# Attention by pairs of units, scores on half the rows, values and sums in one matmul: a decoder layer on one core

## Chip, core and metric

One core of one Trainium2 chip. The metric is the device time of one execution in microseconds (us), in fp32 in and out.

## What is computed

A decoder layer over 32 batches of 128 tokens, 128 features, 16 heads of 8 features. Twice attention with residual and layer norm: SELF (causal, keys and values from x) and CROSS (keys and values from a context of 120 rows). Then a mixture of experts: top 2 of 8, FF 512, Gelu, and a third layer norm.

```python
x = _layernorm(x + _attn(x, x, x, sa_..., True), ln1_g, ln1_b)
x = _layernorm(x + _attn(x, encoder_output, encoder_output, ca_..., False), ln2_g, ln2_b)
x = _layernorm(x + _moe(x, router_w, router_b, e_w1, e_b1, e_w2, e_b2), ln3_g, ln3_b)
...
scores = jnp.einsum('bqhd,bkhd->bhqk', Q, Kp) / jnp.sqrt(jnp.float32(HD))
a = jax.nn.softmax(scores, axis=-1)
o = jnp.einsum('bhqk,bkhd->bqhd', a, V).reshape(Bq, Sq, Dm)
return o @ wo + bo
```

## The kernel before

The program has three blocks, one after the other: `attention`, `routing` of the late tiles, `experts`. The work of this case is in the first.

A unit is one batch of one kind (SELF or CROSS), 64 in all. A group is four batches of one kind, a half group two. Each unit has four quarters `u`, of four heads. Every engine runs its own list of instructions in order, and semaphores tie the lists together. The order is written out by hand in `stage(kind, g)` of each engine, called by `stages` (L373): SELF and CROSS groups alternate, the first and last stages are written out, those from 2 to G − 1 stand in a loop (`Fori`) whose waits compare semaphores with register values.

To hold fp32 precision with bf16 matmuls, queries and keys are split into three bf16 parts (ScalarE L715, L720, L723, L726, VectorE L808, L826, POOL L922), stored to DRAM with the copies that six products need (SP L476), and loaded back packed: `k_pack` holds two heads of six slots of eight features on 96 rows, `q_diag` the queries on the diagonal, each head of a pair in its own column block (SP L491, L495). Scores are computed twice. The natural ones (L562 and L564, queries by keys, after a matmul that writes the causal mask for SELF) go to `n_bank`, and VectorE takes the negated maximum of each row (L776). The maximum is split into three bf16 parts (`split_shift`, L749), turned (L515), copied (L688) and put by a DMA (L428) into three more rows per head of `q_diag`, beside rows of ones in `k_pack`. The transposed scores (L582, keys by queries, 256 columns for two heads) so come out shifted, in `t_bank`, and ScalarE takes the exp into `probs` (L700). For SELF, POOL sets what lies above the diagonal to zero (`affine_select`, L890). Both banks are two deep.

Values: 16 heads' matmuls in column groups of 32 (L621), written with `v_wide` for the values and again with `head_ones` for the sums of `probs`. VectorE takes the reciprocal of all 128x128 sums (L813) and multiplies (L815), TensorE applies `wo` (L629), VectorE adds the residual (L785) and takes the moments (L790, L792), POOL the deviation (L899, L901), VectorE normalises (L821). Projections stand between the quarters: source turned (L638, copied L708), keys (L650), queries (L654), values (L597, added to the bias by VectorE L798), x1 turned (L644, copied L711).

Tokens are routed in tiles of 128: `Router`. 24 of 32 tiles are routed within attention, and POOL scatters 14 of them there by indirect DMAs, two per tile (L272); the routing block scatters the other 10 and, once the late router has computed its slots (L247), the 8 late ones. Then the experts run, 39 blocks of 256 rows.

Of the kernel before, what the change touches and what calls it, by code (L numbers as in the profile page):

```python
# [17 lines left out]
NP = H // 2  # L18
SLOTS = 6
ROWS = 2 * SLOTS * HD  # L20
SHIFT = 3
# [20 lines left out]
EARLY_SCATTERED = 14  # L42
IDLE_UNITS = (0, 1, 7, 8, 9, 10)
EARLY_TILES = (G - 2) * GB


def before(kind, g):
    return (CROSS, g - 2) if kind == SELF else (SELF, g + 1)


def behind(kind, g):
    return (CROSS, g - 1) if kind == SELF else (SELF, g + 2)


def exists(g):
    return not isinstance(g, int) or 0 <= g < G


def last_before(kind, g):

    for _ in range(4):
        kind, g = before(kind, g)
        if exists(g):
            return kind, g
    return None


def two_batches_ago(kind, g, b):
    if b >= 2:
        return kind, g, b - 2  # L70
    p = last_before(kind, g)
    return None if p is None else (*p, b + 2)
# [8 lines left out]
def wait_apart(engine, sem, value, passed):  # L81


    if isinstance(value, int):
        return wait(engine, sem, value)
    engine.wait_ge(sem, value)
    engine.sem_inc(passed, 1)


class Router:  # L90
# [4 lines left out]
    def __init__(self, nc, sb, slot, sem, name, first, last, x2_all, tables, rows_dram, counts_before, stage,  # L95
# [18 lines left out]
        if after:  # L114
            for w, end in after.ENDS.items():
                self.base[w] = after.links if w == "step_done" else end * (after.groups if w in self.PER_GROUP else 1)
        self.links = 0
# [61 lines left out]
    def link(self, op):  # L179

        self.links += 1
        op.then_inc(self.sems["step_done"], 1)
        self.await_(self.nc.vector, "step_done", self.links)
# [92 lines left out]
def attention(nc, ctx, t, x2_all, banks, tables, rows_dram, counts_early, q_diag_self, second_rows, early_slot, keep_sem):  # L276
# [3 lines left out]
    sems = lambda n: [sem(f"{n}_self"), sem(f"{n}_cross")]  # L280
# [3 lines left out]
    bq, bk = both("bq", [D, 1]), both("bk", [D, 1])  # L284
    bv_rows = both("bv_rows", [128, D])
    bo_rows = both("bo_rows", [128, D])
    ln_g_rows, ln_b_rows = both("ln_g_rows", [128, D]), both("ln_b_rows", [128, D])
    res_rows = sb("res_rows", [128, D])
# [4 lines left out]
    head_ones = sb("head_ones", [128, 160])  # L293
    minus_half = sb("minus_half", [128, GB])

    xin = [sb("xin_self", [SQ, GB, D]), sb("xin_cross", [SK, GB, D])]
    src_t = [sb("src_t_self", [D, GB * SQ]), sb("src_t_cross", [D, GB * SK])]
    x1_t = sb("x1_t", [D, NT])
    q_res, k_res = sb("q_res", [D, NT]), sb("k_res", [D, NT])
    q_parts, k_parts = both("q_parts", [D, 3, NT], bf16), both("k_parts", [D, 3, NT], bf16)  # L300
    q_diag = [q_diag_self, sb("q_diag_cross", [128, NP, 2, NT], bf16)]
    k_pack = both("k_pack", [128, NP, NT], bf16)
    v_wide = both("v_wide", [128, GB, 4, 160])
    row_max = both("row_max", [SQ, GB, H])
    max_rest = sb("max_rest", [SQ, HB, H])
    max_parts = both("max_parts", [SQ, GB, 2, SHIFT, NP], bf16)
    max_t = both("max_t", [SHIFT * H, NT], bf16)
    probs = sb("probs", [128, 2, H, SQ])
    recip = sb("recip", [128, 2, SQ])
    heads_t = sb("heads_t", [128, 2, SQ])  # L310
    resid = both("resid", [SQ, GB, D])
    summed = both("summed", [SQ, GB, D])
    stats = both("stats", [SQ, GB, 6])
    mean_var = both("mean_var", [SQ, GB, 2])
    var_eps = both("var_eps", [SQ, GB])
    rstd = both("rstd", [SQ, GB])
    z = both("z", [SQ, GB, D])
    zg = both("zg", [SQ, GB, D])

# [3 lines left out]
    VALUES, SUMS, ROWS_OUT = slice(0, 128), slice(128, 256), slice(256, 384)  # L323

    q_dram = [nc.dram_tensor(f"q_dram{k}", (D, SLOTS, NT), bf16, kind="Internal").ap() for k in (SELF, CROSS)]
# [91 lines left out]
    def _(sp):  # L417
# [13 lines left out]
        def stage(kind, g):  # L431
# [7 lines left out]
            if exists(g):  # L439
                shift_rows(kind, g, 1)  # L440
# [946 lines left out]
```

## Time and profile before

| | us |
|---|---|
| Median of 3 runs (lowest, highest) | 816.01 (815.54, 817.13) |
| The profiled execution's own time | 813.92 |
| its span | 811.9 |
| TensorE busy in the span | 598.5 (74%) |
| VectorE | 493.9 (61%) |
| ScalarE | 300.6 (37%) |
| POOL | 356.6 (44%) |

Granted TensorE clock 0.893 of full speed in the mean of the span. Attention fills the span to about 548 us, routing follows to 614, and experts with the last layer norm the rest. A record of a TensorE instruction begins when it starts and its end is modelled, so records of matmuls that follow each other overlap: what a row of matmuls costs is read from one start to the next. PEld rows are weight loads. POOL and SP rows with a q are the queue that issues.

### The profile page before, as it was taken

The page shows a single profiled execution, that of the slowest core. Times are in us where ns is not written, and L with a number is a line of the kernel's source. Part 1 is how long each engine was busy: PE and PEld are TensorE (multiplying, and loading weights), DVE is VectorE, ACT ScalarE, POOL GpSimd, SP SyncE. Part 2 cuts the span into 40 slices and gives each one's busy share as a digit, 9 for nine tenths or more (in the row PEclk, how much of TensorE's full clock was granted, in tenths as well). Part 3 has the DMA queues.
Part 4 walks back from the last instruction along what each step waited for, and adds up shares of the span by engine and source line. Part 5 has one row for each costly group of instructions (what it writes and reads, how often), then busy time and mean ns, then how long its engine had stood idle before and what let it go on. Part 6 is the DMA issues. An engine that isn't in the chain of part 4 may idle for free. (4 is left out here: it accounts for less than half of the span.)

```text
span 811.9 us, 21219 instructions
## 1 busy us (share of the span) xinstructions
PE 598.5 (74%) x7350; PEld 461.4 (57%) x7403; DVE 493.9 (61%) x1298; ACT 300.6 (37%) x595; POOL 356.6 (44%) x421
## 2 busy tenths in 40 slices
PE   2677679879779779679779896672006999999782
PEld 0445457657557557557557774452005999999630
DVE  5545586787787687797787879844401444444355
ACT  2050354445344345344345446131003444444223
POOL 6060351451451351451451541876761455555545
PEclk9997899999999899999999999695557999999986
DMA  3625653563562553553662404215913454554262
GB/s 117 106 91 98 162 142 71 128 149 83 111 152 79 112 142 82 118 149 79 113 150 74 104 17 133 61 49 124 177 54 103 139 140 138 139 144 140 78 227 84
DMA packets 127370, 92.54 MB, mean 114 GB/s; under 512 B 25688, under 2 KB 116824, under 8 KB 127288
## 3 DMA queue, kind: packets, MB, share of 16 engines
q1 hardware_dynamic: 122744, 81.95, 42.4%
q0 software_dynamic: 4544, 9.38, 3.7%
q8 instruction: 65, 1.06, 0.6%
q14 instruction: 17, 0.14, 0.1%
HBM read 52.27 MB, written 38.24 MB: 111 GB/s over the span
## 5 line engine op out<-in xcount | busy, mean ns | idle before, releaser
L700 ACT ACTIVATE probs<-bank 128x512 f32<-128x512 f32 (+1 forms) x256 | 150.5, 595 | 187.9 <-PE bank L582 185.9
L890 POOL TENSOR_SCALAR_AFFINE_SELECT probs<-probs 128x512 f32<-128x512 f32 x128 | 80.0, 636 | 136.0 <-ACT probs L700 135.7
L776 DVE TENSOR_REDUCE row_max_self<-bank 128x4 f32<-128x512 f32 x128 | 86.6, 687 | 76.0 <-PE bank L564 75.3
L1316 POOL DMA_INDIRECT result_dram<-result,where x78 | 74.7, 958 | 83.6 <-DVE result L1261 59.8
L1225 ACT ACTIVATE hidden<-bank,b_all 128x256 f32<-128x256 f32 x156 | 64.8, 470 | 76.7 <-PE bank L1179 76.0
L776 DVE TENSOR_REDUCE row_max_cross<-bank 128x4 f32<-128x480 f32 x128 | 80.7, 651 | 19.2 <-PE bank L564 17.6
L564 PE MATMUL bank<-k_pack_self,q_diag_self 96*128 96x128 bf16 x512 | 55.7, 237 | 32.7 <-DMA q_diag_self<-q_dram 28.1
L1189 PEld LDWEIGHTS bank<-w_all,hidden 128*128 128x128 f32 x624 | 75.6, 192 | 2.0
L1189 PE MATMUL bank<-w_all,hidden 128*128 x624 | 75.8, 275 | 0.0
L1179 PE MATMUL bank<-x_t,w 128*128 128x256 f32 x312 | 75.7, 387 | 0.0
L621 PE MATMUL bank<-probs,head_ones 128*32 128x128 f32 (+1 forms) x2048 | 70.7, 280 | 0.0
L813 DVE RECIPROCAL recip<-bank 128x128 f32<-128x128 f32 x64 | 60.7, 948 | 11.1 <-PE bank L621 11.1
L564 PE MATMUL bank<-k_pack_cross,q_diag_cross 96*128 96x120 bf16 x512 | 50.7, 225 | 16.4 <-DMA q_diag_cross<-q_dram 9.2
L1179 PEld LDWEIGHTS bank<-x_t,w 128*128 128x128 f32 x312 | 57.5, 195 | 6.5
L621 PEld LDWEIGHTS bank<-probs,head_ones 128*32 128x32 f32 (+1 forms) x2048 | 53.3, 111 | 12.9 <-issue 12.6
L564 PEld LDWEIGHTS bank<-k_pack_self,q_diag_self 96*128 96x128 bf16 x512 | 44.1, 106 | 25.0 <-issue 11.2
L582 PE MATMUL bank<-q_diag_cross,k_pack_cross 128*120 128x256 bf16 x256 | 53.4, 295 | 4.2 <-ACT probs L700 2.6
L564 PEld LDWEIGHTS bank<-k_pack_cross,q_diag_cross 96*128 96x128 bf16 x512 | 36.0, 102 | 36.0 <-issue 14.7
L582 PE MATMUL bank<-q_diag_self,k_pack_self 128*128 128x256 bf16 x256 | 51.3, 283 | 4.1 <-DMA q_diag_self<-max_t_self 3.7
L562 PE MATMUL bank<-mask,ident_b 128*128 128x512 bf16 x76 | 32.6, 429 | 27.0 <-DMA q_diag_self<-q_dram 13.0
L562 PEld LDWEIGHTS bank<-mask,ident_b 128*128 128x128 bf16 x128 | 13.3, 104 | 67.9 <-issue 54.1
L1169 PE MATMUL bank<-ident,x_rows 128*128 128x128 f32 x78 | 15.8, 286 | 47.8 <-DMA x_rows<-rows_dram 47.8
(261 smaller groups left out, 1048.7 us busy)
## 6 DMA issues: line engine op xcount, KB each, us to landing
w<-in_L_xattn_e_w SPq DMA_DIRECT2D x39, 256.0 KB, 2.6
k_pack_self<-k_dram SPq DMA_DIRECT2D x16, 384.0 KB, 5.2
q_diag_self<-q_dram SPq DMA_DIRECT2D x32, 192.0 KB, 6.3
q_diag_cross<-q_dram SPq DMA_DIRECT2D x32, 192.0 KB, 5.7
k_pack_cross<-k_dram SPq DMA_DIRECT2D x16, 360.0 KB, 5.0
x_rows<-rows_dram SPq DMA_DIRECT2D x39, 130.0 KB
q_dram<-q_parts_self SPq DMA_DIRECT2D x16, 256.0 KB, 2.5
q_dram<-q_parts_cross SPq DMA_DIRECT2D x16, 256.0 KB, 2.5
```

The source lines that it names most:

```text
L562: nc.tensor.matmul(bank[:], ident_b[:], mask[:].rearrange("p h k -> p (h k)"), start=True, stop=False)
L564: mm = nc.tensor.matmul(bank[:, i * keys:(i + 1) * keys], q_diag[k_][0:ROWS, 2 * u + i // 2, i % 2, b_ * SQ:(b_ + 1) * SQ], k_pack[k_][0:R ...
L582: mm = nc.tensor.matmul(t_bank[u % 2][0:KEYS[kind], i * 256:(i + 1) * 256].rearrange("p (c q) -> p c q", c=2), k_pack[kind][:, a, b * KEYS ...
L621: mm = nc.tensor.matmul(o_bank[b_ % 2][32 * j:32 * j + 32, VALUES if u == 1 else SUMS], lhs, probs[0:keys, b_ % 2, 4 * j + c], start=c == ...
L700: nc.scalar.activation(probs[0:keys, b % 2, 4 * u:4 * u + 4].rearrange("p h q -> p (h q)"), t_bank[u % 2][0:keys, :], ACT.Exp, scale=SCORE ...
L776: nc.vector.tensor_reduce(row_max[k_][:, b_, 4 * u:4 * u + 4], n_bank[u % 2][:, 0:4 * keys].rearrange("p (h k) -> p h k", h=4), AX.X, ALU. ...
L813: nc.vector.reciprocal(recip[:, b_ % 2], o_bank[b_ % 2][:, SUMS]).then_inc(recip_done[k_], 1)
L890: nc.gpsimd.affine_select(out=p, in_=p, compare_op=ALU.is_ge, fill=0.0, base=0, pattern=[[0, 4], [1, SQ]], channel_multiplier=-1).then_inc ...
L1179: nc.tensor.matmul(hb[2 * i + c // 2][:, c % 2 * BLK:(c % 2 + 1) * BLK], w1[i][:, c * 128:(c + 1) * 128], xt[i][:], start=True, stop=True) ...
L1189: mm = nc.tensor.matmul(yb[i][:, a * D:(a + 1) * D], hid[i][:, c, a * 128:(a + 1) * 128], w2[:, bass.ds(e, 1), c, :].rearrange("p a d -> p ...
L1225: nc.scalar.activation(hid[i][:, c, :], hb[2 * i + c // 2][:, c % 2 * BLK:(c % 2 + 1) * BLK], ACT.Gelu, bias=b1[:, bass.ds(e, 1), c]).then ...
L1316: nc.gpsimd.indirect_dma_start(result_dram, bass.IndirectOffsetOnAxis(ap=where[r][:, a:a + 1], axis=0), res[r][:, a, :], None).then_inc(pl ...
```

## The change

Attention is rewritten; routing loses its early scatters; the experts stay.

- The order is a list of units: 14 SELF, then two CROSS and two SELF in turn, then CROSS. Each engine goes through slots −10 to 69, without a loop. In slot n stand the natural scores of unit n + 4, the transposed scores and exps of unit n, values of n − 1, heads and output of n − 2, residual and moments of n − 3.
- `q_pack` and `k_pack` hold two heads on opposite halves of the rows, eight rows per pair of head and feature place: six slots, and in the last two rows of each half the shift, now in two parts instead of three. There is no diagonal. Natural scores use 62 rows, transposed ones 64; in a quarter four of the one are issued in turn with four of the other, on opposite halves. Packs lie in a ring of five half groups.
- Three parts are stored instead of six copies; six DMAs for keys and six for queries per half group fill the slots, each into 16 partitions eight apart.
- `v_ext` holds a head's values and a one, so a single run of 16 matmuls gives values and sums. ScalarE copies them, TensorE turns them to rows of queries, VectorE takes a reciprocal of 16 columns and multiplies, TensorE turns the heads back. The bias of the values is folded into the residual.
- From VectorE to ScalarE: normalising, copy of values. From VectorE to POOL: the split of the shift.
- 12 tiles are routed and scattered in slots 41 to 59, 8 more in 57 to 63, 12 stay for the routing block.

```diff
-ROWS = 2 * SLOTS * HD
-SHIFT = 3
+PITCH = 8
+HALF = 64
+ROWS = HALF - 2
+SHIFT = 2
...
+AHEAD = 14
+LEAD = 4
+RING = 5
+
+def unit_order():
+    selfs, crosses = [(SELF, b) for b in range(B)], [(CROSS, b) for b in range(B)]
+    order = selfs[:AHEAD]
+    for i in range(0, B, 2):
+        order += crosses[i:i + 2] + selfs[AHEAD + i:AHEAD + i + 2]
+    return order
...
+TURN_AT = {group: OPENS[group] - 10 for group in GROUPS}
+KEY_AT = {group: OPENS[group] - 8 for group in GROUPS}
+QUERY_AT = {(kind, g): OPENS[kind, g] - 7 if kind == SELF else max(OPENS[kind, g] - 7, CLOSES[SELF, g] + 5) for kind, g in GROUPS}
+PACK_AT = {h: max(QUERY_AT[kind, g] + 1, 2 * h - 2 * RING + 2) for h, (kind, g, _) in enumerate(HALF_GROUPS)}
...
+NAT_SIDE = (0, 1, 0, 1)
+PROB_SIDE = (1, 0, 1, 0)
...
+        def store_keys(i, kind, part, ready):
+            sp.wait_ge(ready, i + 1)
+            sp.dma_start(k_dram[i][:, part], k_parts[i % 2][:, part, 0:GB * KEYS[kind]]).then_inc(k_stored[i % 2], 16)
...
+        def pack(h):
...
+            if h >= RING:
+                sp.wait_ge(t_done, 8 * (h - RING + 1))
...
+            sp.wait_ge(k_stored[i % 2], 16 * PARTS * (i // 2 + 1))
+            for s in range(SLOTS):
+                sp.dma_start(k_pack[s:128:PITCH, r, :, 0:HB * keys],
+                             k_dram[i].rearrange("(a c) s t -> c a s t", a=NP)[:, :, K_PARTS[s], cols(keys)]).then_inc(packed[r], 16)
+            sp.wait_ge(q_stored[i % 2], 16 * PARTS * (i // 2 + 1))
+            for s in range(SLOTS):
+                sp.dma_start(q_pack[s:128:PITCH, r],
+                             q_dram[i].rearrange("(a c) s t -> c a s t", a=NP)[:, :, Q_PARTS[s], cols(SQ)]).then_inc(packed[r], 16)
...
+        def scores(n, u):
+            m = n + LEAD
+            nat, main = scored(n), opened(n)
+            if nat:
...
+                if j_n == 0 and u == 0:
+                    pe.wait_ge(packed[r_n], 16 * 2 * SLOTS * (m // 2 // RING + 1))
+                wait(pe, max_done, 4 * m + u - 1)
+                bank = n_bank[u % 2]
+                if kind_n == SELF:
+                    nc.tensor.matmul(bank[:], ident_b[:], mask[:].rearrange("p h k -> p (h k)"), start=True, stop=False)
+            if main:
...
+                if j == 0 and u == 0:
+                    pe.wait_ge(shifted[r], 32 * (n // 2 // RING + 1))
+                wait(pe, exp_done, 4 * n + u - 1)
+            for i in range(4):
+                if nat:
+                    r0, a = HALF * NAT_SIDE[u], 4 * (u // 2) + i
+                    mm = nc.tensor.matmul(bank[:, i * keys_n:(i + 1) * keys_n], q_pack[r0:r0 + ROWS, r_n, a, j_n * SQ:(j_n + 1) * SQ],
+                                          k_pack[r0:r0 + ROWS, r_n, a, j_n * keys_n:(j_n + 1) * keys_n],
+                                          start=kind_n == CROSS, stop=kind_n == CROSS or i == 3)
...
+                if main:
+                    r0, a = HALF * PROB_SIDE[u], 4 * (u // 2) + i
+                    mm = nc.tensor.matmul(t_bank[u % 2][0:keys, i * SQ:(i + 1) * SQ], k_pack[r0:r0 + HALF, r, a, j * keys:(j + 1) * keys],
+                                          q_pack[r0:r0 + HALF, r, a, j * SQ:(j + 1) * SQ], start=True, stop=True)
...
+        def weighted_values(k):
...
+            for side in range(2):
+                for c in range(2):
+                    for j in range(4):
+                        head = 8 * side + 2 * j + c
+                        flat = v_ext[kind][0:keys, b % GB].rearrange("p h w -> p (h w)")
+                        at = 32 * head + 16 * (1 - c)
+                        mm = nc.tensor.matmul(o_bank[k % 2][32 * j:32 * j + 32, SQ * side:SQ * (side + 1)], flat[:, at:at + 32],
+                                              probs[0:keys, k % 2, PROB_SLOT[head]], start=c == 0, stop=c == 1)
...
+        def turn_rows(k):
...
+            for side in range(2):
+                mm = nc.tensor.transpose(o_bank[k % 2][:, 256 + 128 * side:384 + 128 * side], values[:, k % 2, side], ident[:])
...
+        def turn_heads(k):
...
+            nc.tensor.transpose(o_bank[k % 2][:, TURNED], heads[:, k % 2], ident[:]).then_inc(heads_turned, 1)
...
+        def copy_values(i, kind, g):
...
+            nc.scalar.activation(v_ext[kind][0:keys, :, :, 16:24].rearrange("p b h i -> p (b h) i"),
+                                 m0[0:keys, :].rearrange("p (b h i) -> p (b h) i", b=GB, i=HD), ACT.Copy).then_inc(v_copied, 1)
...
+        def copy_rows(k):
...
+            nc.scalar.activation(values[:, k % 2].rearrange("p s q -> p (s q)"), o_bank[k % 2][:, 0:256], ACT.Copy).then_inc(o_copied, 1)
...
+        def copy_heads(k):
...
+            nc.scalar.activation(heads_t[:, k % 2], o_bank[k % 2][:, TURNED], ACT.Copy).then_inc(heads_copied, 1)
...
+            for j in rows:
+                op = nc.scalar.activation(x2_all[:, GB * g + j, :], summed[kind][g % 2][:, j], ACT.Identity, bias=offset[l % 2][:, j:j + 1],
+                                          scale=rstd[l % 2][:, j:j + 1])
...
+        def normalised_heads(k):
...
+            rows = o_bank[k % 2][:, 256:512].rearrange("p (h w) -> p h w", w=16)
+            v.reciprocal(recip[:, k % 2], rows[:, :, HD]).then_inc(recip_done, 1)
+            v.tensor_tensor(heads[:, k % 2].rearrange("p (h i) -> p h i", i=HD), rows[:, :, 0:HD],
+                            recip[:, k % 2].unsqueeze(2).to_broadcast([SQ, H, HD]), ALU.mult).then_inc(heads_done, 1)
...
-            early.scatter(range(EARLY_SCATTERED, EARLY_TILES))
             router.scatter(range(LATE_TILES))
```

## Rows read from the trace of the kernel before

**Rows 1.** Stretch 112:480: busy of PE, PEld, DVE, ACT, POOL; PEclk; DMA share; GB/s.
```profile
112.00:480.00 368.00, 302.79 (x4808) 226.40 (x4854) 281.75 (x660) 159.24 (x288) 140.54 (x177) 0.95 0.48 111
```

**Rows 2.** The same stretch, for the exps of L700 alone: ScalarE busy (instructions).
```profile
112.00:480.00 368.00, 116.11 (x197) 0.95 0.48 111
```

**Rows 3.** Who waited for whom in 112:480: us in total, times, longest.
```profile
ACT probs L700 <- PE bank L582: 150.8, 101, 5.1
...
PEld bank L562 <- issue: 38.8, 34, 4.4
PE bank L564 <- DMA q_diag_self<-q_dram: 25.4, 6, 4.6
```

**Rows 4.** TensorE in order of time: start, us, instructions [idle before].
```profile
205.74 0.39 PE L562 MATMUL bank<-mask,ident_b 128*128 128x512 bf16 x1 [2.92 <-issue]
...
210.04 0.38 PE L562 MATMUL bank<-mask,ident_b 128*128 128x512 bf16 x1
210.26 0.39 PE L564 MATMUL bank<-k_pack_self,q_diag_self 96*128 96x128 bf16 x4
210.48 0.38 PE L582 MATMUL bank<-q_diag_self,k_pack_self 128*128 128x256 bf16 x2
210.80 1.08 PE L621 MATMUL bank<-probs,head_ones 120*32 120x128 f32 x32
...
218.53 0.60 PE L638 MATMUL bank<-ident,xin_self 128*128 128x128 f32 x4
```

**Rows 5.** Groups of instructions: busy, mean ns of one, idle before.
```profile
L700 ACT ACTIVATE probs<-bank 128x512 f32<-128x512 f32 (+1 forms) x256 | 150.5, 595 | 187.9 <-PE bank L582 185.9
...
L890 POOL TENSOR_SCALAR_AFFINE_SELECT probs<-probs 128x512 f32<-128x512 f32 x128 | 80.0, 636 | 136.0 <-ACT probs L700 135.7
...
L813 DVE RECIPROCAL recip<-bank 128x128 f32<-128x128 f32 x64 | 60.7, 948 | 11.1 <-PE bank L621 11.1
...
L815 DVE TENSOR_TENSOR heads_t<-bank,recip 128x128 f32<-128x128 f32 x64 | 18.7, 292 | 2.2
...
L1235 ACT ACTIVATE f_z<-bank,f_nb,f_rs 128x128 f32<-128x128 f32 x32 | 12.0, 456 | 28.9 <-DVE f_nb L1292 28.9
...
L688 ACT ACTIVATE max_t_self<-bank 48x256 bf16<-48x256 bf16 x16 | 6.0, 372 | 27.0 <-PE bank L515 27.0
```

**Rows 6.** SP's packing and shift DMAs by source line: issue ns min/median/max.
```profile
L491 SPq DMA_DIRECT2D k_pack_cross<-k_dram x16: 320/324/1273, 88.4 to 503.1; - x16
...
L495 SPq DMA_DIRECT2D q_diag_self<-q_dram x32: 311/472/1732, 19.8 to 421.6; - x32
L495 SPq DMA_DIRECT2D q_diag_cross<-q_dram x32: 313/533/1469, 90.0 to 504.1; - x32
...
DMA to landing us min/median/max: 3.6/5.9/8.0
...
L428 SPq DMA_DIRECT2D q_diag_self<-max_t_self x32: 698/744/951, 35.8 to 457.5; - x32
```

**Rows 7.** TensorE's first natural and first transposed scores, in order of time.
```profile
25.04 0.58 PE L562 MATMUL bank<-mask,ident_b 128*128 128x512 bf16 x1 [12.99 <-DMA q_diag_self<-q_dram]
...
38.86 0.39 PE L582 MATMUL bank<-q_diag_self,k_pack_self 128*128 128x256 bf16 x2 [1.34 <-DMA q_diag_self<-max_t_self]
```

**Rows 8.** End of attention and the routing stage, in order of time.
```profile
541.37 0.60 ACT L700 ACTIVATE probs<-bank 120x512 f32<-120x512 f32 x1 [0.77 <-PE bank L582]
...
547.12 0.18 DVE L792 BATCH_NORM_AGGREGATE mean_var_cross<-stats_cross 128x2 f32<-128x6 f32 x1
...
570.94 0.41 DVE L247 CAST late_slot<-late_slot_f 128x16 int32<-128x16 f32 x1
...
549.66 0.25 POOL L899 TENSOR_SCALAR var_eps_cross<-mean_var_cross 128x4 f32<-128x4 f32 x1
...
560.11 1.10 POOL L272 DMA_INDIRECT rows_dram<-q_diag_self,early_slot  x1 [0.19 <-issue]
...
604.49 0.96 POOL L272 DMA_INDIRECT rows_dram<-rb_rows,late_slot  x1 [0.30 <-issue]
```

More of the change, by code:

```diff
@@ L468, in _ @@
-        KEY, QUERY = (k_parts, k_dram, k_stored), (q_parts, q_dram, q_stored)
-        def store(kind, n, what, part, ready, slots):
-            parts, dram, stored = what
-            wait(sp, ready[kind], n + 1)
-            cols = GB * KEYS[kind] if what is KEY else NT
-            copies = len(range(SLOTS)[slots])
-            sp.dma_start(dram[kind][:, slots, :],
-                         parts[kind][:, part, 0:cols].unsqueeze(1).to_broadcast([D, copies, cols])).then_inc(stored[kind], 16)
@@ L498, in _ @@
-        stages(sp, stage)
-        for kind in (SELF, CROSS):
-            sp.wait_ge(k_stored[kind], 16 * 3 * G)
-            sp.wait_ge(q_stored[kind], 16 * 4 * G)
+                load_x(2)
+                load_context(0)
+            for i, kind, g in groups_at(TURN_AT, n + 3):
+                if kind == SELF and g > 2:
+                    load_x(g)
+                if kind == CROSS and g > 0:
+                    load_context(g)
+            for h in range(UNITS // 2):
+                if PACK_AT[h] == n:
+                    pack(h)
@@ L679, in _, with claim, turn_source @@
-        stages(pe, stage)
+        free = {0: (), 1: ()}
+        def claim(m):
+            for signal, value in free[m]:
+                pe.wait_ge(signal, value)
+        def turn_source(i, kind, g):
+            claim(0)
+            keys = KEYS[kind]
+            if kind == SELF:
+                pe.wait_ge(x_in[g], 16)
+            else:
+                pe.wait_ge(c_in[g % 2], 16 * (g // 2 + 1))
+            for j in range(GB):
+                src = x2_all[:, GB * g + j, :] if kind == SELF else ctx_in[g % 2][:, j, :]
+                mm = nc.tensor.transpose(m0[:, j * keys:(j + 1) * keys], src, ident[0:keys, 0:keys])
+            mm.then_inc(src_done, 1)
+            free[0] = ((src_copied, i + 1),)
@@ new lines, in weighted_values @@
+        def weighted_values(k):
+            kind, b = ORDER[k]
+            keys = KEYS[kind]
+            if kind == SELF:
+                pe.wait_ge(select_done, 4 * self_units(k + 1))
+            else:
+                pe.wait_ge(exp_done, 4 * k + 4)
+            if b % GB == 0:
+                pe.wait_ge(v_copied, GROUP_INDEX[kind, b // GB] + 1)
+            wait(pe, sum_done, k - 1)
+            for side in range(2):
+                for c in range(2):
+                    for j in range(4):
[4 more added lines that the diff above has]
+                                              probs[0:keys, k % 2, PROB_SLOT[head]], start=c == 0, stop=c == 1)
+            mm.then_inc(pv_done, 1)
```

1139 lines of the change are left out of this document (598 added, 541 removed).

## The prediction

> **What bounds the kernel now.** I read the stretches first. From 112 to 480 us, where attention runs at its steady rate, TensorE is busy 302.79 of 368 us (82%), VectorE 281.75 (77%), ScalarE 159.24 (43%) and the DMA engines 48% [rows 1]. The exps counted alone give the rate: 197 in 368 us, four to a unit (one batch of one kind), so 49.25 units at 7.47 us [rows 2]. Per unit TensorE is busy 6.15 us, VectorE 5.72, ScalarE 3.23. The waits say how these engines hold each other [rows 3]: ScalarE waits 150.8 us for the transposed scores of L582, and TensorE sits before the mask of L562 for 38.8 us of "issue", up to 4.4 at a time, and 25.4 us for packed queries. So TensorE sets the pace, in order, and loses part of its idle time to the loop and to packing. One such issue gap, 2.92 us, stands in the timeline [rows 4]. A gain must come from fewer TensorE columns per unit, and it lasts until another engine is as full.
>
> **TensorE, per unit.** (a) Values and sums: 32 records of L621, from 210.80 on, take 1.08 us [rows 4], and a unit now has two such runs. The change keeps one: −1.05. (b) Added: two transposes of values and one of heads. Four 128-column float32 transposes (L638) take 0.60 us, 0.15 each [rows 4]: +0.45. (c) Scores: four L564 matmuls start at 210.26 and are done with by 210.48, so 0.22 us a quarter, and the two 256-column matmuls of L582 hold as many columns, again 0.22. The change makes them four and four of 128 columns on opposite 64-row halves. The trace shows no row halves. The nearest rows are the 32-column groups of L621, on four column strips: 32 float32 records of 128 columns in 1.08 us, 0.03 each, where the L638 records of the same width on the whole array take 0.15 [rows 4]; strips run side by side. Bounds: −0.88 per unit (four quarters fully side by side) to 0. I take −0.88. (d) The mask stays on 128 rows, between score matmuls on 64, so a SELF unit changes array shape 8 more times. From L582 to L621, the one change of shape in the rows, 0.32 us pass where 0.22 of work stands [rows 4]: 0.10 each, 0.8 per SELF unit, 0.4 on average; bounds 0 to 0.17 each, what L564's record of 0.39 us hangs over its 0.22. Sum: 6.15 − 1.05 + 0.45 − 0.88 + 0.40 = 5.07.
>
> The Trainium skill (TensorEngine Tiling (Array Packing), Key Properties) says that changing the tiling mode drains TensorE, while tiles within a mode work independently. The 0.10 us row agrees; by a full drain at the bound of 0.17 the sum would be 5.35.
>
> **ScalarE, per unit.** Four exps, 0.595 each [rows 5], stay: 2.38. Six copies of 512 columns per group of four units (source, two parts of keys and of queries, and now the values), priced as an exp: 3.57, 0.89 each unit. The x1 copy, for SELF groups only: 0.07. Shift copy, 0.372 per two units [rows 5]: 0.19. New: values and sums, 128x256, between 0.372 (256 columns, L688) and 0.595, taken 0.40; heads, 128x128, between 0 and 0.456, taken 0.35; normalising moved here from VectorE, 0.456 as L1235 [rows 5]. Sum 4.74. ScalarE goes from slack to second.
>
> **VectorE, per unit.** The reciprocal falls from 128 columns (0.948 us, L813) to 16, between 0 and 0.948, taken 0.25, since an eighth of the width leaves 0.12 and a fixed part: −0.70. Normalising and the copy of values leave it, one 128x128 operation each, at least 0.29 each as L815 [rows 5]: −0.58. The shift's split leaves too (not priced). Sum 4.44.
>
> **POOL.** A SELF unit's four selects cost 2.5 (0.636, L890) [rows 5]. In the first 14 units, all SELF, it also splits shifts; later pairs give it free slots. Hidden while a slot lasts over 5 us. The adds, scatters and thirds only change place.
>
> **SP.** This is the queue that gets more. Now a half group is packed by 3 DMAs, then by 12 of a sixth part each, so 24 per four units; bytes packed stay, bytes stored halve. An issue of L491 takes 0.324 us in the median, one of L495 0.472 to 0.533 but up to 1.73; the two shift DMAs of each half group cost 0.744 each [rows 6]. Issues of 16 partitions stand in no row, so 0.32 to 1.73 bound them; I take 0.5, as L495. Then 24 x 0.5 + 4 x 0.744 + 7 others x 0.5 = 18.5 us per four units, in the 23.3 that the slots below give. It fits. But the last part of a group's queries leaves POOL about 1.3 slots (7.6 us) ahead of the first score that needs it, and six issues (3 us), a landing of 5.9 us in the median [rows 6] and the store ahead of them take longer: TensorE waits some 3 us in each group. It waits for packed queries now too, 25.4 us in 49 units [rows 3], and that stays in the efficiency below.
>
> **From engine to rate.** TensorE's 82% includes 38.8 us of issue before L562, some of it at the loop's turn; the new code has no loop. With 302.79 of 329 its share would be 92%. But three engines at 4.4 to 5.1 us wait for each other more often than two, so I take 87%, between: 5.07 / 0.87 = 5.83 us per unit, against 7.47.
>
> **The sum, against the profiled execution (813.92 us, span 811.9; the median of the runs is 816.01, 2.1 above).** Today the first score matmul starts at 25.04, the first transposed scores at 38.86 [rows 7], the last exp at 541.37 [rows 8]. After: slot 0 also needs the natural scores of unit 4, whose group is projected in slots −4 and −3 and whose 12 first packs must land. Bounds 39, nothing lost, and 53, if the 13.8 us between these two rows pass once more while TensorE waits; I take 45. Then 60 slots at 5.83: 350. The last 4 have no natural scores: ScalarE alone, 2.38 + 0.40 + 0.35 + 0.46 = 3.6 each, 14. Last exp ends at 409 instead of 541.97: −133. Behind it POOL today finishes scatters before it may do the last deviation, at 549.66, though the moments, at 547.12, take under 0.2 [rows 8]; those scatters are earlier now: −2.4. Routing: 36 scatters of 1.26 us now run in one row from 560.11 to 605.45 [rows 8]. After, 12 late tiles instead of 8 and no early ones left: 24 scatters (30.3) that can begin only when the late slots are known, now 571.35 (L247) [rows 8], 11 us after the first scatter, and some 3 later with three groups of four tiles. 14 + 30 against 45: 1 us less, counted as nothing. The experts aren't touched. 813.9 − 133 − 2.4 = 678.5, and as a median 681.
>
> **Rivals.**
> *TensorE stays the bound, with no side-by-side work.* Then it holds 5.07 + 0.88 = 5.95 us per unit, 6.8 at 87%: 60 x 6.8 = 408, 58 more: 739. For it: no row shows row halves, and the mask stands between them. Against: the column strips.
> *The array drains in full at each change of shape.* By the 0.17 us bound TensorE holds 5.35, 6.15 us at 87%: 60 x 0.32 is 19 more, 700. For it: the gap of 0.32 us in [rows 4]; against, only 0.10 of that is the change. The page on tiling, cited above, states this rule.
> *The pipeline closes up.* The new order is unrolled, four units ahead, and leaves each engine slack: ScalarE's and TensorE's 4.7 to 5.1 at 95%, 5.2 us. 60 x 5.2 is 38 less: 643. Against: 77% and 82% now, with buffers two deep as before.
> *SP becomes the bound and the kernel is slower.* Packing is 24 issues in order, with shifts behind them that the transposed scores wait for. With p the mean issue, four units need 6.5 + 24p. No gain is left when a slot is 8.08 us (135.4 us over 60 slots more than 5.83), that is p = 1.08. At p = 1.3, 37.7 us per four units, 9.4 each: 60 x 9.4 is 214 more than forecast, 895. For it: issues up to 1.73, and 16-partition destinations that no row shows. Against: medians of 0.32 to 0.53, and DMA engines with the same bytes to pack and fewer to store.
> *Nothing changes* would need 8.08 us per unit by chance.
>
> **Chances.** Forecast 0.50 (its own range 655 to 710), full drains 0.08, TensorE without side-by-side work 0.20, closed pipeline 0.14, slower 0.07, same 0.01 (0.2% is about what this measurement can tell from no change). Faster is the sum of the first four, 0.92. The range goes from the closed pipeline, 640, to TensorE without side-by-side work and the late end of the start, 750 (739 and 8 of start); it takes in the bounds of drains and start, and leaves out the slower case and the far ends.
>
> **What would show it.** Right: exps at 5.6 to 6.1 us per unit in the middle; a score quarter of eight matmuls within 0.25 to 0.3 us, with starts on both halves interleaved; L621's run once per unit; ScalarE near 80% busy; VectorE near 75%; pack issues near 0.5 us; scatters in the routing stage 24. Wrong: score quarters of 0.44 us and TensorE over 90%; SP busy without gap and TensorE waiting for packed queries in each group over 5 us; a mask that stands alone with 0.2 us either side; or a first transposed score after 53 us.

## The result, and the profile after

The changed kernel takes 848.72 us (median of 4 runs, 848.21 to 850.72) against 815.77 of the kernel before on the same chip: a ratio of 1.041, 95% interval 1.038 to 1.044. It is slower. The prediction said 681.0, with a range of 640 to 750 and a chance of 0.92 for faster. Here and below, runs more than 1.5% above the fastest of the same kernel (two of the four of e9, and two of the kernel before beside it) stand outside the medians.

Here is the stretch from 112 to 480 us that [rows 1] show for before, with the same columns:

```profile
112.00:480.00 368.00, 250.41 (x3417) 168.00 (x3413) 180.38 (x463) 186.54 (x415) 152.72 (x243) 0.84 0.30 81
```

These are TensorE's waits in the whole span for packed queries and for ScalarE's copy of values (us in total, times, longest):

```profile
PE bank L589 <- DMA q_pack<-q_dram: 59.9, 8, 12.9
PE bank L580 <- DMA q_pack<-q_dram: 52.2, 8, 13.8
PE bank L625 <- ACT values L777: 41.9, 43, 9.3
```

In the stretch from 112 to 480 no engine is full: TensorE 68%, VectorE 49%, ScalarE 51%, DMA 30%. Instead, over the whole span, TensorE stands 112.1 us before packed queries, 16 times, as many as there are groups; 13.8 of it is at the very first scores, which waited 12.99 before too [rows 7]. The other 15 took 98.3, 6.6 each. In 112:480 alone it is 68.6 us, 11 times, where [rows 3] had 25.4 for SELF. A second row of before has 4.1 for CROSS, which the prediction did not count:

```profile
PE bank L564 <- DMA q_diag_cross<-q_dram: 4.1, 3, 2.5
```

The granted clock in that stretch fell from 0.95 to 0.84. The exps of slots 17 to 43, counted as in [rows 2], give the rate (the second line has the engines in the same stretch):

```profile
199.10:419.30 220.20, 63.48 (x108) 0.84 0.30 82
...
199.10:419.30 220.20, 152.71 (x2091) 103.12 (x2090) 105.24 (x260) 110.52 (x245) 81.50 (x135) 0.84 0.30 82
```

108 exps are 27 units at 8.16 us, against 7.47 before and 5.83 forecast. One opening of a group shows where they go. On TensorE, in order of time (a quarter, another change, then the wait):

```profile
262.92 0.38 PE L580 MATMUL bank<-mask,ident_b 128*128 128x512 bf16 x1
263.23 0.23 PE L589 MATMUL bank<-k_pack,q_pack 62*128 62x128 bf16 x1
263.23 0.23 PE L596 MATMUL bank<-q_pack,k_pack 64*128 64x128 bf16 x1
...
263.41 0.22 PE L589 MATMUL bank<-k_pack,q_pack 62*128 62x128 bf16 x1
263.41 0.22 PE L596 MATMUL bank<-q_pack,k_pack 64*128 64x128 bf16 x1
263.56 0.39 PE L580 MATMUL bank<-mask,ident_b 128*128 128x512 bf16 x1
...
267.87 0.39 PE L634 MATMUL bank<-wo_cross,heads_t 128*128 128x128 f32 x2
275.76 0.28 PE L589 MATMUL bank<-k_pack,q_pack 62*128 62x120 bf16 x1 [7.51 <-DMA q_pack<-q_dram]
```

The same time on SP, whose rows are DMA issues:

```profile
255.57 8.54 SPq L443 DMA_DIRECT2D q_dram<-q_parts  x3
264.15 1.37 SPq L468 DMA_DIRECT2D q_pack<-max_t  x2
265.62 4.61 SPq L457 DMA_DIRECT2D k_pack<-k_dram  x6
270.26 3.82 SPq L461 DMA_DIRECT2D q_pack<-q_dram  x6
274.19 4.06 SPq L457 DMA_DIRECT2D k_pack<-k_dram  x6
```

And on POOL, in the same view, the last part of those queries:

```profile
262.60 1.16 POOL L1039 TENSOR_TENSOR q_parts<-q_res,q_parts 128x512 bf16<-128x512 f32 x1
```

POOL is done at 263.76, and only then can SP issue the third store, until 264.1. Behind it SP issues in order two shifts, six packs of keys and six of queries. The last of these issues starts at 273.5, and its data land 2.2 us after that start (the median of all is 2.3). From POOL's end to TensorE's start is 12.0 us. TensorE was ready for these queries at 268.25, 4.5 us after POOL. The difference is the wait of 7.51. The other openings vary in their lead, from -0.7 to 8.8 us. Over the 15 behind the first, POOL's end is 11.6 us ahead of TensorE's start in the mean (10.5 to 13.7) and the lead is 5.1, which leaves 6.6. TensorE then comes back at half its clock (windows; columns as in [rows 1]):

```profile
262.00:268.00 6.00, 4.91 (x77) 3.07 (x77) 4.24 (x11) 3.77 (x10) 4.21 (x6) 1.00 0.13 38
268.00:275.70 7.70, 0.25 (x3) 0.06 (x1) 0.55 (x2) 0.03 (x1) 1.04 (x3) 0.71 0.40 94
275.70:279.70 4.00, 3.73 (x56) 3.03 (x58) 1.62 (x4) 1.09 (x2) 0.00 (x0) 0.50 0.33 94
279.70:285.00 5.30, 4.43 (x49) 3.40 (x50) 3.02 (x8) 3.38 (x8) 0.00 (x0) 0.51 0.44 124
```

Before the wait it ran at 1.00 (2.4 GHz), behind it at 0.50 (1.2 GHz) for over nine microseconds; then it was at 1.00 again. At this opening the loss so goes on behind the end of the wait. In the 27 units TensorE was busy 5.66 us each (152.71 / 27).

SP's issues (ns min, median, max), which answer to [rows 6], and the landing of the packs, counted from the start of an issue:

```profile
L461 SPq DMA_DIRECT2D q_pack<-q_dram x192: 561/600/2097, 22.1 to 530.7; - x192
L468 SPq DMA_DIRECT2D q_pack<-max_t x64: 610/655/781, 42.6 to 556.9; - x64
L457 SPq DMA_DIRECT2D k_pack<-k_dram x192: 532/600/1798, 18.2 to 525.3; - x192
...
DMA to landing us min/median/max: 2.2/2.3/3.8
```

Where the difference to the forecast sits, by the starts of the exps and the ends of the last exp and the last scatter (us; e13 is the fastest kernel of the experiments, in its profiled execution of 725.26):

| | forecast | after | e13 |
|---|---|---|---|
| to the first exp | 45 | 55.3 | 51.3 |
| 60 slots | 350 | 496.8 | 385.4 |
| last four, to the end of the last exp | 14 | 24.7 | 17.9 |
| to the end of the last scatter | 61 | 66.8 | 63.9 |
| the rest of the span | 206.5 | 205.4 | 205.0 |
| span | 677 | 849.0 | 723.5 |

The start is the same wait: TensorE meets the second group's queries at

```profile
54.02 0.61 PE L580 MATMUL bank<-mask,ident_b 128*128 128x512 bf16 x1 [8.43 <-DMA q_pack<-q_dram]
```

and the last four units are held up by POOL's scatters, which stand in its order ahead of a deviation whose moments were ready at 566.00:

```profile
570.76 0.97 POOL L295 DMA_INDIRECT rows_dram<-second_rows,second_slot  x1 [0.31 <-issue]
571.80 0.24 POOL L1045 TENSOR_SCALAR var_eps<-mean_var 128x4 f32<-128x4 f32 x1
...
573.79 0.88 ACT L788 ACTIVATE x_all<-summed_cross,offset,rstd 128x128 f32<-128x128 f32 x2 [7.38 <-POOL offset L1050]
...
574.57 0.57 ACT L765 ACTIVATE probs<-bank 120x512 f32<-120x512 f32 x1
...
575.82 0.26 ACT L782 ACTIVATE heads_t<-bank 128x128 f32<-128x128 f32 x1
575.98 0.37 ACT L777 ACTIVATE values<-bank 128x256 f32<-128x256 f32 x1
576.24 0.59 ACT L765 ACTIVATE probs<-bank 120x512 f32<-120x512 f32 x1
```

ScalarE waits 7.38 us before the normalising, and the last exps stand behind that.

### The profile page after: what moved, and what is told of

Same layout as the page of the kernel before. It is cut to its first block and busy times, and to the rows that moved or that the text cites. A ratio compares the mean times of both kernels' runs of the same rounds, so it can differ in the third digit from the quotient of the medians.

```text
span 849.0 us, 18245 instructions
## 1 busy us (share of the span) xinstructions
PE 563.0 (66%) x6064; PEld 409.7 (48%) x6065; DVE 376.5 (44%) x1088; ACT 357.1 (42%) x805; POOL 377.7 (44%) x522
## 5 line engine op out<-in xcount | busy, mean ns | idle before, releaser
L873 DVE TENSOR_REDUCE row_max<-bank 128x4 f32<-128x512 f32 (+1 forms) x256 | 170.9, 669 | 260.4 <-PE bank L589 259.7
L589 PE MATMUL bank<-k_pack,q_pack 62*128 62x120 bf16 (+1 forms) x1024 | 109.1, 240 | 59.9 <-DMA q_pack<-q_dram 59.9
L589 PEld LDWEIGHTS bank<-k_pack,q_pack 62*128 62x128 bf16 x1024 | 67.1, 105 | 127.6 <-DMA q_pack<-q_dram 61.4
L596 PE MATMUL bank<-q_pack,k_pack 64*120 64x128 bf16 (+1 forms) x1024 | 107.4, 246 | 0.0
L596 PEld LDWEIGHTS bank<-q_pack,k_pack 64*120 64x120 bf16 (+1 forms) x1024 | 71.0, 129 | 1.5 <-ACT probs L765 0.6
L625 PE MATMUL bank<-ident,values 128*128 128x128 f32 x128 | 30.3, 321 | 41.9 <-ACT values L777 41.9
L618 PE MATMUL bank<-probs,v_ext_cross 120*32 120x128 f32 x1024 | 45.2, 332 | 10.3 <-DVE summed_self L893 6.2
L618 PE MATMUL bank<-probs,v_ext_self 128*32 128x128 f32 x1024 | 41.1, 310 | 15.7 <-DVE summed_cross L893 6.4
L618 PEld LDWEIGHTS bank<-probs,v_ext_cross 120*32 120x32 f32 x1024 | 34.7, 132 | 17.1 <-ACT probs L765 13.6
L618 PEld LDWEIGHTS bank<-probs,v_ext_self 128*32 128x32 f32 x1024 | 31.4, 123 | 21.6 <-issue 13.6
```

Of the source, the lines that this page charges most:

```text
L589: mm = nc.tensor.matmul(bank[:, i * keys_n:(i + 1) * keys_n], q_pack[r0:r0 + ROWS, r_n, a, j_n * SQ:(j_n + 1) * SQ], k_pack[r0:r0 + ROWS, ...
L596: mm = nc.tensor.matmul(t_bank[u % 2][0:keys, i * SQ:(i + 1) * SQ], k_pack[r0:r0 + HALF, r, a, j * keys:(j + 1) * keys], q_pack[r0:r0 + HA ...
L618: mm = nc.tensor.matmul(o_bank[k % 2][32 * j:32 * j + 32, SQ * side:SQ * (side + 1)], flat[:, at:at + 32], probs[0:keys, k % 2, PROB_SLOT[ ...
L625: mm = nc.tensor.transpose(o_bank[k % 2][:, 256 + 128 * side:384 + 128 * side], values[:, k % 2, side], ident[:])
L873: v.tensor_reduce(row_max[:, h % 2, j, NAT_SIDE[u], 4 * (u // 2):4 * (u // 2) + 4], n_bank[u % 2][:, 0:4 * keys].rearrange("p (h k) -> p h ...
```

## The experiments

There are three theories. A: what TensorE waits for at an opening is the chain on SP behind the last query store, and the lead (the time from POOL's end to the point where TensorE is ready) is too short for it. B: the engines' waits for each other set the rate, and the wait for packed queries only stands where they would wait otherwise. C: SP is full by the sum of its issues. Each ratio is to the kernel before, run beside it.

**e1, fewer packs** (4 issues per half group instead of 12; four of the six slots of keys and of queries are left out, so the scores keep the queries' first part with the keys' first and second).

```diff
-            for s in range(SLOTS):
+            for s in (0, 3):
```

> Leaves out four of the six slots of every pack (keys and queries), so scores are computed from the first part of each only; every engine's instructions stay, SP issues 4 packs per half group instead of 12. Theory A (the in-order chain on SP behind the last store of a group's queries sets when its first score can start: shift DMAs 1.4 us, 12 packs at 0.62, landing 2.3): 5 us less in each of 16 groups, TensorE's 112 us of waiting for packed queries falls under 35, time 750 to 785. Theory B (the engines' hand-overs set the rate, and TensorE's wait for packs only stands where they would otherwise wait for each other): over 820. Theory C (SP is full as a queue, by its total of issues): also 750 to 785, told from A by the next two.

Measured 761.8 us (759.1 to 764.5), ratio 0.933 (0.928 to 0.938); waits for packed queries 33.3 us instead of 112.1. Eight issues fewer per half group took 87 us off. That is as A and C both have it.

**e2, keys packed ahead of the query stores.**

```diff
+KEY_PACK_AT = {h: max(KEY_AT[kind, g] + 2, 2 * h - 2 * RING + 2) for h, (kind, g, _) in enumerate(HALF_GROUPS)}
...
-        def pack(h):
+        def pack_keys(h):
```

> SP packs a half group's keys as soon as they are stored, ahead of the group's query stores; same DMAs, same number. A: the chain behind the queries loses six issues (3.8 us) per group, 40 to 60 us less, 790 to 810. B: 840 to 855. C: no change, 840 to 855, since SP has as much to issue.

Measured 859.1 us (858.0 to 860.2), ratio 1.052 (1.048 to 1.056): a miss for every theory. SP now issues in bursts:

```profile
262.60 8.07 SPq L458 DMA_DIRECT2D k_pack<-k_dram  x12
270.72 1.57 SPq L444 DMA_DIRECT2D q_dram<-q_parts  x3
272.35 1.37 SPq L474 DMA_DIRECT2D q_pack<-max_t  x2
273.76 8.63 SPq L467 DMA_DIRECT2D q_pack<-q_dram  x12
```

Twelve packs of keys now stand ahead of the stores. At this opening POOL was done at 269.67, and TensorE started at 280.28: 10.6 us, 1.4 less than in the change. Over all openings TensorE waited 123.1 us, once 21.2. Moving the issues within the queue doesn't take them off it. The loss stands at the start: the first two openings waited 21.2 and 12.7 us (13.8 and 8.4 in the change), and the first exp came at 65.6 us instead of 55.3. Slots 17 to 43 took 211.4 us against 220.2, so there the sign was A's, though 8.8 us over 27 slots are far less than it had forecast.

**e3, the lead two slots longer.**

```diff
-TURN_AT = {group: OPENS[group] - 10 for group in GROUPS}
+TURN_AT = {group: OPENS[group] - 12 for group in GROUPS}
...
-    src_t = [sb(f"src_t{i}", [D, NT]) for i in range(3)]
+    src_t = [sb(f"src_t{i}", [D, NT]) for i in range(4)]
```

(keys and queries likewise). In this kernel the group that opens at 52 projects its keys into the bank in which the first router's logits lie, so those logits, and with them the output, are others.

> Source, keys and queries of each group are made two slots earlier (a fourth source buffer for it), same DMAs. A: two slots are 13 us, more than nearly every wait for packed queries (5 to 14 us), so these fall under 20 us in total and the time to 745 to 775. B: over 820. C: 830 to 850, the queue would be late by its total all the same.

Measured 764.5 us (762.5 to 765.5), ratio 0.935 (0.932 to 0.938), with every issue and byte as in the change. So theory C falls: the queue had room, 24 x 0.600 + 4 x 0.655 and some 4 for the rest are 21 us per four units of 32.6. Waits for packed queries were 30.2 us, more than the 20 that A had allowed; three openings still wait 8.8 to 11.3.

**e5, one DMA per pack.** Six copies are stored again, and the fill of the last two rows with them; each pack is one DMA of 128 partitions.

```diff
-            for s in range(SLOTS):
-                sp.dma_start(q_pack[s:128:PITCH, r],
-                             q_dram[i].rearrange("(a c) s t -> c a s t", a=NP)[:, :, Q_PARTS[s], cols(SQ)]).then_inc(packed[r], 16)
+            sp.dma_start(q_pack[:, r],
+                         q_dram[i].rearrange("(a c) s t -> (c s) a t", a=NP)[:, :, cols(SQ)]).then_inc(packed[r], 16)
```

> Six copies are stored again (with broadcast, as before the change) and two pad slots of ones and zeros are filled once per group, so keys and queries of a half group are packed by one DMA of 128 partitions each: 2 issues instead of 12, bytes packed up by a third. Rows, matmuls and all other engines as in the changed kernel. A: the chain behind the queries falls by 6 us, against a landing some 3 us later: 760 to 790. B: over 820. C: 750 to 775.

Measured 790.3 us (786.5 to 794.3), ratio 0.969 (0.964 to 0.974), at the upper edge of A's 760 to 790; waits 61.7 us. Ten of the twelve issues are gone, but a pack of queries of 512 KB lands in 5.9 us in the median instead of 2.3, and 108 MB move instead of 80.

**e7, the longer lead before slot 50 only** (from here on the routers' banks are left alone).

```diff
+EARLIER = {group: 2 if OPENS[group] < 50 else 0 for group in GROUPS}
```

> The lead of two more slots, but only for groups that open before slot 50; the last groups keep the lead of the change. Theory A (TensorE waits at a group's opening for the chain on SP behind the last query store, some 12 us, and a lead of 7 slots is too short for it): nearly all of the gain of the run with the longer lead everywhere (848.7 to 764.5) stays, since twelve openings of sixteen keep it; each opening left alone costs up to 7 us more. 765 to 785 us, waits for packed queries below 60 us in the whole span. Theory B (the engines hold each other whatever the lead): above 800.

Measured 764.6 us (762.8 to 770.4), ratio 0.948 (0.939 to 0.958). The kernel before ran from 801.8 to 811.4 beside it, so its ratio is less sure, and e7 to e10 are compared with each other. Waits 40.8 us. The median is that of e3 and the gain kept, as A has it, with the router's logits as they should be. Slots 17 to 43, first all busy times, then the exps alone:

```profile
172.40:337.40 165.00, 135.73 (x2087) 91.24 (x2086) 104.64 (x260) 109.71 (x245) 80.70 (x133) 0.96 0.37 105
...
172.40:337.40 165.00, 63.42 (x108) 0.96 0.37 105
```

27 units at 6.11 us, TensorE busy 5.03 of them (forecast 5.07), ScalarE 4.06 (4.74), VectorE 3.88 (4.44), at a clock of 0.96.

**e8, one DMA per pack and the lead.**

> One DMA of 128 partitions per pack (six copies are stored, and the fill of the last rows with them) and the longer lead for groups that open before slot 50. Theory A: the two cures act on one chain, so their gains (58 us for one DMA per pack, some 80 for the lead) do not add. With both the chain is covered almost everywhere and TensorE waits for packed queries less than 25 us in the whole span: 735 to 765 us, median slot 6.1 us. Theory C (SP is full by its total of issues, and the lead only moved the work): both add, 700 to 720.

Measured 749.7 us (745.5 to 751.0), ratio 0.926 (0.918 to 0.934); waits 29.9 us, where A had under 25. The 15 us below e7 lie outside the steady slots, which stay at 6.11. The gains of 58 and 84 us don't add, as A says.

**e9, both scores on the same half** (to e7).

```diff
-PROB_SIDE = (1, 0, 1, 0)
+PROB_SIDE = (0, 1, 0, 1)
```

> The longer lead for groups that open before slot 50, and natural and transposed scores of a quarter on the same 64-row half, so that no two matmuls run side by side. The same instructions and bytes. By the forecast's own term side-by-side work is worth 0.88 us of TensorE per unit: a quarter of eight matmuls then takes 0.44 us from first to last instead of 0.22, and where TensorE sets the pace 60 x 0.88 / 0.8 = 66 us more, 830 us. If TensorE at 79% leaves room for it, between 10 and 45 us more, 775 to 810. If the halves did not run side by side at all: no change against the kernel with the same lead.

Measured 803.5 us in two runs (798.5 and 808.4), 39 more than e7: the case in which TensorE has some room (775 to 810). This is one quarter, TensorE in order of time:

```profile
259.87 0.23 PE L590 MATMUL bank<-k_pack,q_pack 62*128 62x128 bf16 x1
259.94 0.22 PE L597 MATMUL bank<-q_pack,k_pack 64*128 64x128 bf16 x1
260.00 0.22 PE L590 MATMUL bank<-k_pack,q_pack 62*128 62x128 bf16 x1
...
260.23 0.22 PE L590 MATMUL bank<-k_pack,q_pack 62*128 62x128 bf16 x1
260.29 0.22 PE L597 MATMUL bank<-q_pack,k_pack 64*128 64x128 bf16 x1
```

The windows view of its slots 17 to 43:

```profile
188.90:370.30 181.40, 160.11 (x2087) 115.06 (x2086) 106.84 (x265) 110.34 (x244) 81.18 (x133) 0.93 0.34 94
```

Now the eight start one by one, 0.42 us from first to last, where those at 263.23 to 263.41 above start in pairs, 0.18 apart. TensorE is busy 5.93 us per unit against 5.03: 0.90 more, where the forecast had 0.88. Not all of it need be the halves, as the clock was 0.93 against 0.96. Between the change and e7 0.12 of clock went with 0.63 us per unit, so 0.03 may stand for some 0.16 (an estimate from these two rows). The slot grew by 0.61.

**e10, no mask in the maxima** (to e7; leaves the mask out of the natural scores).

```diff
-                if kind_n == SELF:
-                    nc.tensor.matmul(bank[:], ident_b[:], mask[:].rearrange("p h k -> p (h k)"), start=True, stop=False)
...
-                                          start=kind_n == CROSS, stop=kind_n == CROSS or i == 3)
+                                          start=True, stop=True)
```

> The longer lead for groups that open before slot 50, and the matmul that writes the causal mask ahead of the natural scores of SELF left out (the row maxima are then taken over all keys; POOL still zeroes the probabilities above the diagonal). 128 matmuls of 512 columns on 128 rows go, and with them the change of shape either side. The forecast had 0.22 us for a mask and 0.10 for each of two changes of shape. Where TensorE sets the pace that is 0.42 x 128 = 54 us of TensorE, some 45 to 60 us less; if the change of shape costs nothing beyond its own work, 28 us or less; if TensorE does not set the pace (waits on ScalarE's and VectorE's copies do), under 15 us less.

Measured 758.0 us (754.6 to 760.4), 7 less than e7. The third expectation holds for the whole, yet the steady slot did fall, from 6.11 to 5.83 us, TensorE's busy time per unit from 5.03 to 4.45. That is 7.6 us in slots 17 to 43, which is also what all 60 slots gained between the two profiled executions (407.4 us against 415.0); the others gained nothing in sum. The waits for packed queries are no reason for that, 40.1 us here and 40.8 in e7. TensorE's waits for the copy of values (51.2 against 44.6) and for the shift rows (7.8 against 3.2) are longer; why was not tried.

**e11, five tiles' scatters behind attention** (to e8).

```diff
-                if 60 <= n < 64 and u in (1, 3):
+                if 60 <= n < 62 and u in (1, 3) and 2 * (n - 60) + u // 2 < 3:
...
+            early.scatter(range(3, 8))
             router.scatter(range(LATE_TILES))
```

> One DMA per pack and the longer lead (749.7 us), and five of the eight tiles that POOL scattered in slots 60 to 63 move to the routing block, ahead of the late tiles. Theory: in POOL's order those scatters stood ahead of the deviation of a closed group (in the profile of the change the last of them before it ends at 571.7, while its moments were ready at 566.0), ScalarE's normalising waits behind that, and the last unit's exps behind ScalarE. With them gone the last exps come some 6 us sooner, and ten scatters of 1.27 us stand in the 18 us in which POOL waited for the late slots: 740 to 745 us. Rival: the end of attention is set by something else, and the time stays at 747 to 751.

Measured 742.3 us (740.5 to 746.4), ratio 0.907 (0.904 to 0.911), 7 less than e8, as expected. The last exp started at 473.1 instead of 477.5: the last four units took 17.5 us instead of 24.7, and what stands ahead of them was 3 us longer. The kernel before took some 811 us beside e8 and 816.9 beside e11 to e14, so these stages of the profiled executions say more here than the two medians.

**e12, a longer lead for the last groups** (to e11).

```diff
-EARLIER = {group: 2 if OPENS[group] < 50 else 0 for group in GROUPS}
-TURN_AT = {group: OPENS[group] - 10 - EARLIER[group] for group in GROUPS}
+EARLIER = {group: 1 if OPENS[group] == 52 else 2 for group in GROUPS}
+TURN_AT = {group: OPENS[group] - 10 - EARLIER[group] // 2 * 2 for group in GROUPS}
```

> The kernel before this one in the list (one DMA per pack, longer lead, scatters behind), and the lead is given to the last three groups too (two slots more for those that open at 56 and 60, one for that at 52). The waits for packed queries left behind slot 40 were 11 us in three openings: if they are what TensorE loses, 5 to 10 us less than that kernel, 732 to 738. If the long slots there come from the router's work and the lower granted clock (0.80 against 0.95 before), under 3 us less.

Measured 745.3 us (741.7 to 746.3), ratio 0.911 (0.907 to 0.915): no gain, the intervals overlap. Waits fell from 31.0 to 26.4 us, but slots 44 to 59 stay long (120.4 us against 117.4), as the expectation's second case has it.

**e13, values copied ahead of the third exp** (to e12).

```diff
+                if u == 2 and opened(n - 1):
+                    copy_rows(n - 1)
                 if opened(n):
                     exp(n, u)
...
-                    if opened(n - 1):
-                        copy_rows(n - 1)
```

> As the kernel before it in the list, and ScalarE copies a unit's values and sums ahead of the third exp instead of behind it. Theory B (the engines' hand-overs are what keeps the steady slots at 6.2 us instead of 5.83): TensorE's wait for that copy, 15.1 us in 28 steady units, falls to a few us, the steady slot falls by some 0.3 us, and 60 slots give 10 to 18 us. Rival: TensorE would wait for the next thing in line instead (the sum of the residual, the exps), and the time falls by under 5 us.

Measured 730.4 us (725.3 to 733.0), ratio 0.895 (0.891 to 0.898). 15 us less than e12, and the fastest of all. Its steady slots, first the exps, then all busy times:

```profile
163.10:320.50 157.40, 62.97 (x108) 0.98 0.66 188
...
163.10:320.50 157.40, 131.21 (x2068) 90.70 (x2088) 103.14 (x262) 112.88 (x246) 80.97 (x134) 0.98 0.66 188
```

27 units at 5.83 us, against 6.19 in e12. ScalarE now does the waiting (the first line is of e12, the second of e13). What is left of TensorE's wait for the copy is 4.2 us:

```profile
PE bank L640 <- ACT values L792: 37.7, 41, 2.2
...
ACT values L792 <- PE bank L633: 53.2, 51, 3.6
```

**e14, the scatters of slots 48 to 59 behind attention too** (to e11).

```diff
-                if 48 <= n < 48 + FIRST_TILES and u == 2:
-                    first_router.scatter([n - 48])
...
+            early.prior.scatter(range(12))
```

> As the first kernel of this list (scatters behind), and the 24 scatters of slots 48 to 59 go to the routing block as well. The prediction counted them as hidden on POOL. If so, attention ends at the same time and 24 x 1.27 = 30 us of POOL are added before the late tiles, less what is left of the wait for the late slots (some 6 us): 764 to 770. If they hold up the shift's split and the queries' third part on POOL, attention gets shorter by as much as 10 to 20 us, and the time is 745 to 760.

Measured 766.3 us (765.1 to 767.1), ratio 0.937 (0.934 to 0.940), 24 more than e11. It lies in the case in which they are hidden (764 to 770). The last exp started 6.2 us sooner (466.9 against 473.1), but only 3.1 of that passed in slots 48 to 59; 2.8 passed before slot 17, where nothing was moved. So 24 scatters, 30 us of POOL, were hidden but for some 3.

## Why the prediction was wrong

**The step that failed** is the one on SP: that the last part of a group's queries leaves POOL 7.6 us ahead of the first score, that six issues, a landing of 5.9 and a store take only some 3 us longer, and that this "stays in the efficiency". At the opening shown the lead was 4.5 us. Behind the store stood fourteen issues, not six: two shifts of 0.655 and six packs of keys came first. From POOL's end to the first shift's issue passed 0.4 us, from there to the start of the last issue 9.3, and from there to TensorE's start, with the landing, 2.3. So it was 12.0 us against 4.5: 7.5 in the place of 3, and 6.6 (11.6 against 5.1) in the mean of the 15 openings behind the first. An efficiency taken from a kernel with 29.5 us of such waits in its 368 could not hold them. e3, which changes neither an issue nor a byte, gave 84 us back; e1 gave 87, e5 58. With the longer lead and the merged packs together (e8) it is 99 of the 168 us between forecast and result; the rest is in the paragraphs below. The prediction had named this among its signs of being wrong, a wait for packed queries in each group of over 5 us. What the forecast did count on SP was near: issues 0.600 against 0.5, 21 us per four units against 18.5. The rival in which SP becomes the bound named the right queue and the right sign for the wrong reason: p was 0.60, far from its point of 1.08. It is the order and the lead, not the sum.

**The clock** was no term. In the 27 units TensorE's busy time was 5.66 us per unit at a clock of 0.84, and with the lead 5.03 at 0.96: 0.63 x 60 is 38 us that came with the waits. The rows show a low clock behind a wait, and a higher clock in the kernel with fewer waits; how the two share in the loss was not separated.

**The terms of TensorE** held once the lead was repaired: 5.03 in e7 against 5.07. Side-by-side work was worth 0.74 to 0.90 (e9, with and without the estimate for the clock) against 0.88. For the changes of shape, from the mask's start to the first score 0.31 us pass where 0.22 of work stands, and from the last pair to the next mask 0.15 where a pair takes 0.06: 0.09 each, taken 0.10. The Trainium skill (TensorEngine Tiling (Array Packing), Key Properties) says that a change of mode drains the array; the trace agrees, with some 0.1 us for it and not the 0.17 of the rival. By these rows a mask costs 0.22 and two changes, 0.40. Taking it out in e10 took less off TensorE's busy time, 0.58 us per unit or some 0.30 for each mask; a busy time also holds the modelled ends of records, and the difference stays open. So the sum's agreement to 0.04 us may in part be luck.

**ScalarE and VectorE** were forecast too full, 4.74 and 4.44 against 4.06 and 3.88. The reciprocal of 16 columns took 0.255 (0.25 taken), the copy of values 0.387 (0.40), that of heads 0.269 (0.35), normalising 0.484 (0.456). The parts were near. On ScalarE it is the sum that was read wrongly: records of instructions in a row overlap (L782 from 575.82 for 0.26 us, L777 already at 575.98), so busy time is below the sum of durations. In e7 the durations add up to 4.70 us per unit, near the forecast's 4.74, where the busy time is 4.06. On VectorE it is the split of the shift, which the forecast let go to POOL without a price. In the trace of before the split (L756 to L762) holds VectorE 0.58 us per unit in the stretch of [rows 1], and 4.44 less that is 3.86.

**The efficiency** of 87% was too high, also without the waits for packs: 6.11 us at 82% of TensorE with the lead repaired. Its upper end of 92% rests on a misread row. The 38.8 us of "issue" in [rows 3] are idle time of the weight loads (PEld), in much of which matmuls ran on. The matmuls' own row is

```profile
PE bank L562 <- issue: 11.7, 4, 2.9
```

and 302.79 of 356 are 85%. The forecast slot of 5.83 us came when ScalarE copied the values first (e13), and then as 4.86 at 83%; in e10 it came with the mask left out. That TensorE waits at L625 for a copy that stands behind an exp was in no step, and cost 15 us (e13 against e12).

**Start, end and routing.** The start at 55.3 lies past the bound of 53, by the same wait. From slot 44 on the forecast had no term of its own: slots 44 to 59 took 132.7 us, and 116.1 in e13 where 5.83 each are 93. The scatters counted as hidden cost some 3 us there (e14), five tiles' in slots 60 to 63 cost 7 (e11). The routing stage took 66.8 us behind the last exp against 63.5 before and 61 forecast: the late slots were known 35 us behind the last exp, against 29 before, where the forecast had added 3. What makes the rest of the long slots behind 44 (some 20 us in e13, at a clock of 0.82 and with the routers' work in them) stays open, as do slots 9 and 10, 20.5 us together.

The forecast kernel would need 677 of span. e13 has 723.5. By the table 6 are left at the start, 35 in the slots (23 from 44 on, 9 in slots 9 and 10), 4 in the last units and 3 in routing.

## What to carry to other kernels

When a load is split into more issues on one queue, price the chain and not the sum: write down everything that the queue issues in order between the last store and the last load, the other steps' DMAs too, add the landing of the last one from the start of its issue, and set that against the time between the producer's end and the first reader, read slot by slot from where both stand in the program. A wait at each group is not an efficiency; it is a term, times the number of groups. And ask of every copy that feeds the bounding engine what stands ahead of it on its own engine.

## What the runs showed of the hardware

- An issue on SP of 16 strided partitions took 0.600 us (64 KB), as much as the tiny shift DMA (0.655, 8 KB) and twice that of 96 partitions in one piece (0.324, L491 in [rows 6]). It landed in 2.3 us, a pack of queries of 512 KB on 128 partitions in 5.4 (e8) to 5.9 (e5), in the median.
- Two bf16 matmuls of 128 columns on opposite 64-row halves start together, in pairs 0.06 us apart; on the same half one starts every 0.06 (e9).
- A wait of 7.5 us was followed by over nine at half the clock (0.50 and 0.51), while TensorE was busy 93% of the first four and 84% of the rest.
